# Adjacency built in tiles of 8 targets instead of 16, with the normalisation of x moved to GpSimd

### What is the reference?

```python
x = x + gnn(layernorm(x), edges)      # two rounds
x = x + ffn(layernorm(x))             # top 2 of 8 experts, no weights
# one round of the gnn:
agg = jax.ops.segment_sum(h[src], dst, num_segments=n)
h = (1.0 + eps) * h + agg
h = relu(h @ Wa + ba); h = h @ Wb + bb    # relu after the first round too
```

### What was edited?

The tile of targets has 8 nodes: there are 400 tiles and 815 items, `pick_m` has 200 columns for each item, and two tiles share a bank. Items go in groups of 8 (9 registers each), with three buffers for the tables in place of two. ScalarE evicts and clears four tiles (two banks) at a time, so again 100 times 800 columns. The normalising and the rounding of x go from ScalarE to GpSimd, which did the third step already. The arrays of the set-up, one column for each item, grow with the items.

```diff
-DT = 16
-NB = 8
-IG = 7
+DT = 8
+SLOT = 256
+QT = 4
+IG = 8
+TB = 3
...
-    IGROUPS = -(-ITEMS // (2 * IG)) * 2
+    IGROUPS = -(-ITEMS // (TB * IG)) * TB
...
+            def norm(t):
+                pool.tensor_scalar(xp_f[:, t, 1, :], xp_f[:, t, 1, :], ln[:, 4, t:t + 1], ln[:, 5, t:t + 1],
+                                   ALU.mult, ALU.add).then_inc(xn_made, 1)
+
+            def round_x(t):
+                pool.wait_ge(xn_made, t + 1)
+                pool.tensor_copy(xp[:, t, 0, :], xp_f[:, t, 1, :]).then_inc(xn_hi, 1)
...
-            for t in range(TILES):
-                split_x(t)
+            pool.wait_ge(rstd_made, 1)
+            for t in range(TILES + 2):
+                if t < TILES:
+                    norm(t)
+                if 1 <= t <= TILES:
+                    round_x(t - 1)
+                if t >= 2:
+                    split_x(t - 2)
...
-            def norm(t):
-                act.activation(xp_f[:, t, 1, :], xp_f[:, t, 1, :], ACT.Identity,
-                               bias=ln[:, 5, t:t + 1], scale=ln[:, 4, t:t + 1]).then_inc(xn_made, 1)
-            def round_x(t):
-                act.wait_ge(xn_made, t + 1)
-                act.copy(xp[:, t, 0, :], xp_f[:, t, 1, :]).then_inc(xn_hi, 1)
...
-                act.copy(strip[:, s % 2, :, c * DT:(c + 2) * DT].rearrange("p s (t d) -> p t s d", t=2),
-                         pair(p).rearrange("p t (s d) -> p t s d", d=DT)).then_inc(evac, 1)
+                act.copy(strip[:, s % 2, :, c * DT * QT:(c + 1) * DT * QT].rearrange("p s (t d) -> p t s d", t=QT),
+                         quad(p).rearrange("p t (s d) -> p t s d", d=DT)).then_inc(evac, 1)
...
-            with pe.Fori(0, IGROUPS // 2) as n:
-                for h in range(2):
+            with pe.Fori(0, IGROUPS // TB) as n:
+                for h in range(TB):
                     for k in range(0, IG + 1, 4):
-                        pe.load(reg[k:k + 4], table[0:1, ds(n * 2 + h, 1), k:k + 4].rearrange("p g k -> p (g k)"))
+                        m = min(k + 4, IG + 1)
+                        pe.load(reg[k:m], table[0:1, ds(n * TB + h, 1), k:m].rearrange("p g k -> p (g k)"))
...
-            with v.Fori(1, IGROUPS // 2) as n:
-                for h in range(2):
-                    v.wait_ge(items_done, n * (2 * IG) + (h - 1) * IG)
-                    onehot_group(n * (2 * IG) + h * IG, h)
+            with v.Fori(1, IGROUPS // TB) as n:
+                for h in range(TB):
+                    v.wait_ge(items_done, n * (TB * IG) + (h - TB + 1) * IG)
+                    onehot_group(n * (TB * IG) + h * IG, h)
```

More of the change, by code:

```diff
@@ L45, in gnn_moe_kernel @@
     ITEMS = CHUNKS + ATILES - 1
-    IGROUPS = -(-ITEMS // (2 * IG)) * 2
+    IGROUPS = -(-ITEMS // (TB * IG)) * TB
     IPAD = IGROUPS * IG
     MC = TILES * DT
+    QUADS = ATILES // QT
     SW = 2 * P
@@ L63, in gnn_moe_kernel @@
     assert TILES == QG * SG and BLKS * BW - TILES == BW - 1 and SLAST == P and MC <= 512
-    assert CB == 4 and CLAST == 32 and ITEMS < IPAD and IGROUPS % 2 == 0 and IPAD <= 1024
-    assert ATILES % 8 == 0 and NB * 512 == 4096 and IG + 1 == 8 and (SW // DT) % 2 == 0
+    assert CB == 4 and CLAST == 32 and ITEMS < IPAD and IGROUPS % TB == 0 and IPAD <= 1024 - QUADS
+    assert ATILES % (4 * QT) == 0 and SLOT * 16 == 4096 and MC <= SLOT and (SW // DT) % QT == 0 and DT * QT == 32
     with ExitStack() as ctx:
@@ L77, in at, with up @@
                 return s_.enter_context(nc.sbuf_tensor(name, shape, dt))
+        def up(size):
+            return -(-size // 32) * 32
         def S(name):
@@ L130, in gnn_moe_kernel @@
         o = 0
[L131 to L134, removed]
+        pick_m = [at(o + h * IG * MC * 2, f"pick_m{h}", [P, IG, MC], F16) for h in range(TB)]
+        pick_s = [at(o + h * IG * P * 2 + TB * IG * MC * 2, f"pick_s{h}", [P, IG, P], F16) for h in range(TB)]
+        o += up(2 * IG * MC * 2)
         edge_k, edge_h, edge_l = (at(o + k * CB * P * 2, f"edge_{c}", [P, CB, P], F16) for k, c in enumerate("khl"))
@@ L137, in gnn_moe_kernel @@
         from_c = at(o, "from_c", [P, CB, IPAD], F16)
-        o += CB * IPAD * 2
+        o += up(CB * IPAD * 2)
         in_c = at(o, "in_c", [P, CB, IPAD], F16)
-        o += CB * IPAD * 2
-        begun = at(o, "begun", [P, CB, ATILES], F16)
-        o += CB * ATILES * 2
+        o += up(CB * IPAD * 2)
+        begun = at(o, "begun", [P, CB, QUADS], F16)
+        o += up(CB * QUADS * 2)
+        o = max(o, TB * IG * (MC + P) * 2)
         item_h = at(o, "item_h", [P, IPAD], F16)
-        o += IPAD * 2 + 16
+        o += up(IPAD * 2)
         col_h = at(o, "col_h", [P, MC], F16)
-        o += MC * 2
+        o += up(MC * 2)
         ones_h = at(o, "ones_h", [P, 2], F16)
         zero = at(o + 32, "zero", [P, 1])
-        o += 64
+        o += up(64)
         item_neg = at(o, "item_neg", [P, IPAD])
-        o += IPAD * 4
+        o += up(IPAD * 4)
         key_part = at(o, "key_part", [P, IPAD])
[L153 to L156, removed]
+        o += up(IPAD * 4)
+        key, src_low = (at(o + k * up(IPAD * 4), n, [P, IPAD, 2], F16) for k, n in enumerate(("key", "src_low")))
+        o += 2 * up(IPAD * 4)
+        assert o <= XPO
         o = X2 - 18432
@@ L163, in gnn_moe_kernel @@
         span_c = at(o + 64, "span_c", [P, 3, CB])
-        o += 128
+        o += up(128)
         item_row = at(o, "item_row", [P, IPAD])
-        o += IPAD * 4
+        o += up(IPAD * 4)
         row_t = at(o, "row_t", [P, IPAD])
-        o += IPAD * 4
+        o += up(IPAD * 4)
         assert o <= X2
@@ L171, in gnn_moe_kernel @@
         table = at(o, "table", [P, IGROUPS, IG + 1], I32)
-        o += IPAD // IG * (IG + 1) * 4
-        ends = at(o, "ends", [P, ATILES // 2], I32)
-        o += ATILES * 2
+        o += up(IGROUPS * (IG + 1) * 4)
+        ends = at(o, "ends", [P, QUADS], I32)
+        o += up(QUADS * 4)
         assert o <= X2 + TILES * D * 4
@@ L177, in gnn_moe_kernel @@
         row_i = at(RING, "row_i", [P, IPAD], I32)
-        row_ends = at(RING + IPAD * 4, "row_ends", [P, ATILES])
+        row_ends = at(RING + IPAD * 4, "row_ends", [P, QUADS])
         assert RING + 2 * TILES * SW * 4 <= X2 - 18432
@@ L354, in _ @@
             for s in range(STRIPS):
-                sp.wait_ge(evac, min((s + 1) * (SW // DT), ATILES) // 2)
+                sp.wait_ge(evac, min((s + 1) * (SW // DT), ATILES) // QT)
                 w = SW if s < STRIPS - 1 else SLAST
@@ L534, in _, with quad @@
             end = act.alloc_register("end")
-            def pair(p):
-                return psum[:, (p % 4) * 1024:(p % 4) * 1024 + 1024].rearrange("p (t c) -> p t c", t=2)[:, :, 0:MC]
+            def quad(p):
+                return psum[:, (p % 4) * 1024:(p % 4) * 1024 + 1024].rearrange("p (t c) -> p t c", t=QT)[:, :, 0:MC]
             def clear(p):
-                act.copy(pair(p), zero[:, :].rearrange("p (a b) -> p a b", a=1).to_broadcast([P, 2, MC])).then_inc(bank_free, 1)
-            def norm(t):
-                act.activation(xp_f[:, t, 1, :], xp_f[:, t, 1, :], ACT.Identity,
-                               bias=ln[:, 5, t:t + 1], scale=ln[:, 4, t:t + 1]).then_inc(xn_made, 1)
-            def round_x(t):
-                act.wait_ge(xn_made, t + 1)
-                act.copy(xp[:, t, 0, :], xp_f[:, t, 1, :]).then_inc(xn_hi, 1)
+                act.copy(quad(p), zero[:, :].rearrange("p (a b) -> p a b", a=1).to_broadcast([P, QT, MC])).then_inc(bank_free, 1)
             act.wait_ge(tables_made, 2)
             act.wait_ge(cols_read, 2)
-            for p in range(NB // 2):
+            for p in range(4):
                 clear(p)
-            act.wait_ge(rstd_made, 1)
-            for p in range(ATILES // 2):
+            for p in range(QUADS):
                 if p % 4 == 0:
                     act.load(end_of, ends[0:1, p:p + 4])
-                s, c = 2 * p // (SW // DT), 2 * p % (SW // DT)
+                s, c = p // (SW // (DT * QT)), p % (SW // (DT * QT))
                 if c == 0 and s >= 2:
@@ L562, in _ @@
                 act.wait_ge(items_done, act.snap(end, min_val=1, max_val=IPAD))
-                act.copy(strip[:, s % 2, :, c * DT:(c + 2) * DT].rearrange("p s (t d) -> p t s d", t=2),
-                         pair(p).rearrange("p t (s d) -> p t s d", d=DT)).then_inc(evac, 1)
-                if p + NB // 2 < ATILES // 2:
+                act.copy(strip[:, s % 2, :, c * DT * QT:(c + 1) * DT * QT].rearrange("p s (t d) -> p t s d", t=QT),
+                         quad(p).rearrange("p t (s d) -> p t s d", d=DT)).then_inc(evac, 1)
+                if p + 4 < QUADS:
                     act.wait_ge(evac, p + 1)
[L567 to L571, removed]
+                    clear(p + 4)
             def take_sums(b):
@@ L668, in _ @@
             for b in range(CB):
-                mm = pe.matmul(psum[0:1, 3072 + IPAD:3072 + IPAD + ATILES], ones_h[0:CP[b], 0:1], begun[0:CP[b], b, :],
```

(37 more changed lines are left out.)

### What did one profiled run look like?

The page is one execution under the profiler, slowest core; times in us unless marked ns, Lnnn a source line. Parts: engine busy times, 40 slices in busy tenths (PEclk is TensorE's granted clock), DMA queues, the critical chain, the costliest instruction groups (busy, mean ns, idle before and its releaser), DMA issues.

```text
span 1316.4 us, 17866 instructions
## 1 busy us (share of the span) xinstructions
PE 1134.4 (86%) x5370; PEld 832.6 (63%) x5371; DVE 435.8 (33%) x1080; ACT 352.5 (27%) x669; POOL 193.3 (15%) x177
## 2 busy tenths in 40 slices
PE   3566666629999999999999999999999925999996
PEld 0222223218565656656587888888888925999995
DVE  7887787731010101010102212221222252333331
ACT  1777777730111111111110000000000102444342
POOL 1110111100000000000004020202022030444443
PEclk9987777769999999999999999999999956999998
DMA  7233433476232423333286253534343183344442
GB/s 215 100 162 137 199 162 137 199 269 207 101 132 80 159 81 120 133 115 104 91 317 226 84 183 110 169 120 152 104 145 100 53 305 94 63 72 70 65 71 30
DMA packets 76081, 178.93 MB, mean 136 GB/s; under 512 B 12450, under 2 KB 51307, under 8 KB 74373
## 3 DMA queue, kind: packets, MB, share of 16 engines
q1 hardware_dynamic: 63446, 159.72, 34.5%
q0 software_dynamic: 12144, 18.61, 6.8%
q10 hardware_dynamic: 447, 0.00, 0.0%
HBM read 114.37 MB, written 64.61 MB: 136 GB/s over the span
## 4 chain that ended last, share of the span: by engine, by line
PE 71%; DMA 9%; DVE 7%; issue 5%; ACT 5%; SPq 2%; DVEq 0%; POOL 0%; POOLq 0%; ACTq 0%
PE psum L710 34%; PE psum L739 7%; PE psum L729 7%; DMA out_dram<-yb,dest_i 6%; PE psum L692 6%; PE psum L847 4%; PE psum L858 4%; DVE pick_m L977 4%; PE psum L776 3%; PE psum L721 3%; ACT strip L563 2%; ACT psum L540 2%; PE psum L713 1%; DMA ring<-a_d 1%; SPq L395 1%
## 5 line engine op out<-in xcount | busy, mean ns | idle before, releaser
L710 PE MATMUL psum<-ring,gp 128*128 128x512 f32 (+1 forms) x1400 | 325.6, 384 | 2.4 <-DVE diag_lo L1008 1.9
L710 PEld LDWEIGHTS psum<-ring,gp 128*128 128x128 f32 x1400 | 248.2, 189 | 49.9 <-issue 2.7
L692 PE MATMUL psum<-pick_m,pick_s 128*128 128x400 f16 x616 | 154.7, 407 | 97.6 <-DVE pick_m L977 43.5
L710 PE MATMUL psum<-ring,xp 128*128 128x512 f32 (+1 forms) x700 | 174.9, 398 | 18.2 <-DVE diag_lo L1008 18.2
L692 PEld LDWEIGHTS psum<-pick_m,pick_s 128*128 128x128 f16 x616 | 69.1, 112 | 182.6 <-issue 162.6
L710 PEld LDWEIGHTS psum<-ring,xp 128*128 128x128 f32 x700 | 125.9, 190 | 52.4 <-issue 29.4
L977 DVE TENSOR_TENSOR pick_m<-key,col_h 128x2800 f16<-128x2800 f16 x88 | 142.5, 1620 | 0.0
L847 PEld LDWEIGHTS psum<-xbT,w_now 128*128 128x128 f32 x864 | 107.0, 195 | 4.9 <-ACT xbT L629 2.2
L847 PE MATMUL psum<-xbT,w_now 128*128 128x128 f32 x864 | 107.7, 279 | 1.4 <-DVE w_now L1173 0.9
L490 POOL DMA_INDIRECT out_dram<-yb,dest_i x54 | 85.3, 1580 | 141.1 <-DMA out_dram<-yb,dest_i 100.5
L858 PE MATMUL psum<-we,hbT 128*128 x432 | 102.0, 379 | 0.0
(11 more groups left out here) (176 smaller groups left out, 825.9 us busy)
## 6 DMA issues: line engine op xcount, KB each, us to landing
ring<-a_d SPq DMA_DIRECT2D x60, 1280.0 KB, 5.7
a_d<-strip SPq DMA_DIRECT2D x12, 3200.0 KB, 9.0
we<-in_L_ffn_W_dram SPq DMA_DIRECT2D x2, 4096.0 KB, 23.1
xb<-rows_d SPq DMA_DIRECT2D x54, 128.5 KB, 2.0
g_d<-g_st POOLq DMA_DIRECT2D x11, 512.0 KB, 3.2
ring<-a_d SPq DMA_DIRECT2D x10, 320.0 KB, 3.3
xp_f<-in_x_dram SPq DMA_DIRECT2D x1, 3072.0 KB
xs<-in_x_dram SPq DMA_DIRECT2D x1, 3072.0 KB
```

What stands on the lines that cost most here:

```text
L692: pe.matmul(psum[:, ds(off, MC)], pick_s[:, h, k, :], pick_m[:, h, k, :], start=False, stop=False, skip_group_check=True).then_inc(items_d ...
L710: mm = pe.matmul(to[:, 0:w], of, moving, start=(s == 0 and k == 0), stop=last and not mine)
```

### What were the times without the change?

| what | value |
|---|---|
| median of 3 runs | 1315.58 us (1314.1 to 1316.52) |
| profiled execution | 1318.28 us, span 1316.4 us |
| adjacency loop | about 34 to 276 us of the span |
| granted TensorE clock, 98 to 165 us | 0.74 of full |
| busy, 98 to 165 us (67 us) | PE 44.64, DVE 50.91, ACT 49.73, POOL 7.17 us |
| TensorE products (L692) | 616, mean 407 ns |
| tables (L977) | 88 of each kind, means 1620 and 685 ns |
| strips to DRAM (`a_d`) | 12 of 3200 KB, 9.0 us to landing |

### What was expected?

The prediction took VectorE to bound the loop: 1.15 times 190 us, about 219 us, 23 us less. With 5 us more set-up and the remainder unchanged, net 18 us less: 1298 us, range 1270 to 1330.

### Did it help?

Slower: a run takes 15.4% more time than it did.

The changed kernel takes 1518.19 us (1517.68 to 1518.24, four runs) against 1314.92 us before on the same chip: a ratio of 1.154, 95% interval 1.152 to 1.156. The profiled execution has a span of 1516.5 us.

The account below looks back on a forecast made before the run.

Parts of the forecast that it names:

- the sum's frame: Loop: VectorE is the busiest engine with about 190 us; the loop takes 1.15 times that, about 219 us, 23 us less.
- TensorE's idle time: Loop before the change: TensorE idles 98 us before its products, most of it waiting for tables.
- The ninth register and its load: TensorE's sequencer: 102 sets of nine registers instead of eight; its part, 1.65 us of issue in one step, does not shrink.
- The tables: VectorE in the loop: the two table forms take some 1030 and 750 ns, 181 us in all over 102 groups.
- evictions and clears: ScalarE in the loop: it keeps its 165 us on these and loses the 25 us on x.
- the set-up: Before the loop: 816 columns in place of 616, column sums from 5.07 to about 6.7 us; 5 us more in all.
- the 10 us added for it: VectorE in the loop: allowance for table comparisons slowed beside GpSimd's 75 operations on x, bringing 181 us to about 190 us.
- The products: TensorE in the loop: products of half the columns fall well below 407 ns, but there are 816 of them.
- The strongest other side: TensorE's sequencer sets the loop's pace: 2.5 us a group, 102 groups 255 us, kernel 1334 us; slower by over 0.2%: chance 0.24.

### Why was the prediction wrong?

**The main cause.** The change gave each group a record of nine words (36 bytes) in the table from which TensorE's sequencer loads its registers. Loads of four registers whose address is no multiple of 16 bytes take 1.0 us instead of 0.33 us, and three groups in four now begin on such an address. With the ninth word in an array of its own, so that the loads were aligned and all else stayed, the changed kernel fell from 1518.2 to 1401.3 us: 117 us of the 203. In the traces the register loads fell by as much, from 247.5 to 131.4 us in sum. Turned round, the kernel before with its table moved by four bytes rose from 1316.3 to 1448.7 us.

**The rest, 85 us.** It is sequencer time too. The records of the sequencer split the 84 us by which the loop with aligned loads is longer than the one before (322.3 against 238.8 us): the third load of each group, with the register instruction ahead of it, takes 57 us; the 200 added products take 24 us at 0.12 us each, the 28 added loads of four 6 us, all else 2 us, and 5 us of waits for tables and banks went away. A third load added to the kernel before cost about as much for each group, 41.1 us over 88. In line with this, the change with groups of 7 items, which needs two aligned loads, took 1375.2 us: its 117 groups took 2.50 us each, so even then more groups and products cost more than the narrower products brought back.

**The step that failed** is the sum's frame: that the loop takes 1.15 times its busiest engine, VectorE, with 190 us. It took 438.9 us. I had seen that no engine was full, read TensorE's idle time as mostly waiting for tables, and scaled it with VectorE's work. Even by the page's label, tables ended only 43.5 of the 97.6 us, and 13.5 us of that lay before the first product. The ninth register and its load were named, with the remark that the sequencer's part would not shrink, but the sum had no term for them. The trace after says the opposite of the frame: VectorE waited 258 us for TensorE's products. TensorE was behind because its sequencer was, and that has no busy time on the page: it was occupied nearly all the time before the change too, with about 6 us of waits for tables and banks in the loop after its first group. The releaser that the page names before a product (the table comparison) was only the last semaphore event; behind the first product of the changed kernel that label stands on 103 us of gaps, while the sequencer waited 0.6 us for tables and banks together after its first group.

**What was right.** The tables were forecast at 1030 and 750 ns and took 1022 and 728 ns; ScalarE kept its evictions and clears at 826 and 828 ns and lost the work on x; the set-up grew, by 2.5 us rather than 5. GpSimd did all its work on x before 100 us, and the 10 us added for it were not needed: the tables took 178.5 us in all, where 190 us were forecast. None of the work on tables, strips and x set the pace of the loop, so what was saved there did not show. The products were one size that was off: they were to fall well below 407 ns and took 370 ns.

**The strongest other side** was named with the right engine, the sequencer with 2.5 us a group and 1334 us, but at too low a cost: a group took 4.30 us (438.9 us over 102). It had taken 2.71 us before the change, with eight registers (238.8 us over 88), and takes 3.16 us with nine and aligned loads (322.3 us over 102). What it lacked most was that nine words instead of eight change not only how many loads there are but where they lie.

**The strip stores** make it worse. In the kernel before, a load of four takes 0.33 us and most often about 0.92 us while a strip goes to DRAM; of the unaligned loads in the changed kernel, the longest took 3.45 us, and one of 3.43 us lies in the gap of 6.9 us behind 216 us. This holds for the trace; the kernel without strip stores was not tried.

**TensorE's clock** is no explanation either: the granted clock was 1.00 in the changed loop (40 to 478 us), where the kernel before had 0.74 from 98 to 165 us, so the slow loop ran at the higher level, 2.4 GHz. In the kernel before with its table moved by four bytes the clock was 0.50, but there the loads alone grew by 141 us and the loop by 135 us.

The Trainium skill, page "Runtime: NRT & Kernel Launch", section "Instruction fetch mechanics", puts a register load at about 200 ns a register, in bulk too. It speaks of loads that the runtime injects, so it need not hold for a kernel's own loads from a table in SBUF. The unaligned loads here come near it (1.0 us for four, 250 ns each); the aligned ones do not: four in 332 ns, one in 311 ns. For these loads the measurement decides.

### What carries over to other kernels?

Where an engine's instructions take offsets from registers, count its register loads and their records as work on the path, and keep the records at multiples of 16 bytes: here one word too many cost 117 us. When a loop has no full engine, and the others wait for one that shows "issue" or little work, look at that engine's sequencer instructions by source line, and at how much of the loop they fill, before you shrink the work of the others. A quick test of pace is to add one such instruction to a loop: if the kernel grows by its full time, little hides it.

### What did the hardware show that I had not expected?

A load of four registers took 332 ns at addresses that are multiples of 16 bytes and about 1000 ns at others, with a displacement of 4 bytes as with 8 or 12; a load of one took 303 to 316 ns. While a 3200 KB strip store ran, the medians in the kernel before went to about 0.92 us for an aligned load, and unaligned ones reached 3.4 us in the changed kernel. Why an unaligned load takes longer stays open: how the sequencer reads the words was not measured.
